# A semaphore for each of sixteen indirect scatters, in place of one for four

## What was changed

Each scatter in flight adds to a semaphore of its own, `s_scat[j][k]`, sixteen in all, where the four scatters of a step shared `s_scat[j]`. VectorE and SyncE, which waited once for the four of a step together, now wait four times, once for each. The instructions of GpSimd are the same but for the semaphore that a scatter names.

```diff
-        s_scat = [sem(f"s_scat{j}") for j in range(J)]
+        s_scat = [[sem(f"s_scat{j}_{k}") for k in range(K)] for j in range(J)]
...
             def load_rows(i, j):
                 if not (isinstance(i, int) and i == 0):
-                    sp.wait_ge(s_scat[j], 16 * K * i)
+                    for k in range(K):
+                        sp.wait_ge(s_scat[j][k], 16 * i)
...
             for j in range(J):
-                sp.wait_ge(s_scat[j], 16 * K * PR)
+                for k in range(K):
+                    sp.wait_ge(s_scat[j][k], 16 * PR)
...
             j = J - 1
-            sp.wait_ge(s_scat[j], 16 * K * (ROUNDS - 1))
+            for k in range(K):
+                sp.wait_ge(s_scat[j][k], 16 * (ROUNDS - 1))
...
             for j in range(J):
-                sp.wait_ge(s_scat[j], 16 * K * ROUNDS if j < J - 1 else 16 * (K * (ROUNDS - 1) + 1))
+                for k in range(K):
+                    sp.wait_ge(s_scat[j][k], 16 * (ROUNDS - 1 if j == J - 1 and k else ROUNDS))
...
                     g.indirect_dma_start(rows_dram[ph], bass.IndirectOffsetOnAxis(pos[0:parts, j, k:k + 1], 0),
-                                         feat[0:parts, j, k, :], None).then_inc(s_scat[j], 16)
+                                         feat[0:parts, j, k, :], None).then_inc(s_scat[j][k], 16)
...
             def to_int(s, j, i):
                 v.wait_ge(s_pick, K * (s + 1))
                 if not (isinstance(i, int) and i == 0):
-                    v.wait_ge(s_scat[j], 16 * K * i)
+                    for k in range(K):
+                        v.wait_ge(s_scat[j][k], 16 * i)
```

## The program it belongs to

```python
row = edge_index[0]                                   # src, unsorted
seg_sum = jax.ops.segment_sum(edge_attr, row, num_segments=N)
seg_max = jax.ops.segment_max(edge_attr, row, num_segments=N)
cnt = jax.ops.segment_sum(jnp.ones((edge_attr.shape[0], 1)), row, num_segments=N)
seg_mean = seg_sum / jnp.maximum(cnt, 1.0)
seg_max = jnp.where(cnt > 0, seg_max, 0.0)
h = jnp.concatenate([seg_sum, seg_max, seg_mean, u[batch]], axis=1)
h = jax.nn.relu(h @ W1 + b1)
out = layernorm(x + h @ W2 + b2)
```

## The kernel as it stood

| | before |
|---|---|
| time, median of 3 | 2769.5 us |
| profiled execution, span | 2771.3 us |
| first and last scatter begin | 141.2 and 2346.8 us |
| GpSimd (POOL) busy | 2058.0 us (74%) |
| of that in the 1661 scatters | 1698.3 us, mean 1022 ns |
| VectorE (DVE) busy | 1584.0 us (57%) |
| TensorE (PE) busy | 1888.7 us (68%) |
| ScalarE (ACT) busy | 1129.3 us (41%) |

### Its profile

How to read it: one execution, slowest core, us unless ns; L and a number is a source line. 1 busy time by engine, 2 the same in 40 slices (tenths; PEclk the granted TensorE clock), 3 DMA queues, 4 the chain that set the end, 5 groups by cost and what they waited for, 6 DMA issues and landing times.

```text
span 2771.3 us, 55304 instructions
## 1 busy us (share of the span) xinstructions
PE 1888.7 (68%) x12948; PEld 1393.0 (50%) x12948; DVE 1584.0 (57%) x7527; ACT 1129.3 (41%) x3242; POOL 2058.0 (74%) x1881
## 2 busy tenths in 40 slices
PE   5877777777777777777777767777788884000088
PEld 4665555555555555655555545555566663000055
DVE  9966555555555444446677766777533331995046
ACT  6854444444444444444444444444444442000022
POOL 2077777777777777777777777777777777998775
PEclk9998888877887777767777778787755555555555
DMA  2000000000001101112122222122211111463122
GB/s 66 0 24 24 24 24 24 25 24 24 24 24 26 25 25 25 25 25 75 31 93 99 74 99 97 52 99 74 75 26 25 25 25 54 188 251 143 25 42 49
DMA packets 141543, 150.99 MB, mean 54 GB/s; under 512 B 50923, under 2 KB 133926, under 8 KB 137382
## 3 DMA queue, kind: packets, MB, share of 16 engines
q1 hardware_dynamic: 81926, 116.52, 12.2%
q0 software_dynamic: 59552, 33.87, 5.6%
HBM read 65.12 MB, written 85.12 MB: 54 GB/s over the span
## 4 chain that ended last, share of the span: by engine, by line
POOL 45%; issue 33%; DMA 8%; PE 6%; DVE 4%; ACT 1%; DVEq 1%; POOLq 1%; ACTq 0%; SPq 0%
POOL sorted_rows L421 39%; POOL gs L463 6%; DMA sorted_rows<-feat,pos 4%; DMA gs<-scanned_rows,ga 3%; DVE cn_hi L518 2%; PE banks L936 1%; PE banks L931 1%; ACT table L1070 1%; PE banks L943 1%; PE banks L910 1%; DMA gs<-scanned_rows,gb 1%; PE banks L920 1%; PE banks L918 1%; DVE picked L603 1%; PE banks L880 1%
## 5 line engine op out<-in xcount | busy, mean ns | idle before, releaser
L421 POOL DMA_INDIRECT sorted_rows<-feat,pos x1661 | 1698.3, 1022 | 606.6 <-issue 486.7
L936 PE MATMUL banks<-table,loTf 128*128 128x98 f32 x3328 | 901.4, 362 | 0.0
L936 PEld LDWEIGHTS banks<-table,loTf 128*128 128x128 f32 x3328 | 690.5, 256 | 0.1
L931 PE MATMUL banks<-oh_hi,oh_lo 128*128 128x98 bf16 x1664 | 442.5, 266 | 248.3 <-ACT table L1070 246.7
L1057 ACT ACTIVATE loT<-banks 128x512 bf16<-128x512 bf16 x416 | 248.5, 597 | 718.1 <-PE banks L910 716.7
L1070 ACT ACTIVATE table<-banks 128x98 f32<-128x98 f32 x1664 | 423.3, 254 | 156.2 <-PE banks L931 148.3
L611 DVE CAST pos<-posf 128x4 int32<-128x4 f32 x416 | 76.2, 183 | 677.9 <-DMA sorted_rows<-feat,pos 671.2
L603 DVE SCALAR_TENSOR_TENSOR picked<-banks,oh_hi 128x98 f32<-128x98 f32 x1664 | 330.1, 254 | 221.7 <-PE banks L937 217.3
L937 PE MATMUL banks<-oh_hi,earlier 128*128 128x98 bf16 x1664 | 443.1, 266 | 0.0
L931 PEld LDWEIGHTS banks<-oh_hi,oh_lo 128*128 128x128 bf16 x1664 | 201.9, 121 | 470.3 <-ACT table L1070 462.9
L1061 ACT ACTIVATE earlier<-banks 128x512 bf16<-128x512 f32 x416 | 248.6, 597 | 336.8 <-PE banks L920 336.3
(11 more groups left out here) (146 smaller groups left out, 2147.4 us busy)
## 6 DMA issues: line engine op xcount, KB each, us to landing
scanned_rows<-sc SPq DMA_DIRECT2D x16, 3328.0 KB, 10.5
xs<-sorted_rows SPq DMA_DIRECT2D x16, 1664.0 KB, 9.2
sorted_rows<-feat,pos POOLq DMA_INDIRECT x1661
feat<-in_edge_attr SPq DMA_DIRECT2D x415, 64.0 KB
out<-xs SPq DMA_DIRECT2D x13, 224.0 KB, 2.5
gs<-scanned_rows,ga POOLq DMA_INDIRECT x98, 2.5
gs<-scanned_rows,gb POOLq DMA_INDIRECT x98, 2.5
sc<-in_src SPq DMA_DIRECT2D x1, 416.0 KB, 3.2
```

What stands on the lines that cost most here:

```text
L421: g.indirect_dma_start(rows_dram[ph], bass.IndirectOffsetOnAxis(pos[0:parts, j, k:k + 1], 0), feat[0:parts, j, k, :], None).then_inc(s_sca ...
L931: mm(C, oh_lo[:, j, :, k], oh_hi[:, j, :, k], start=False, stop=True, skip_group_check=True).then_inc(s_C, 1)
L936: mm(row, loTf[:, j % 2, k, :], table[:, k % 2, :], start=True, stop=False)
```

## Measured

Change in run time: +0.53%.

The changed kernel takes 2783.5 us (median of 4 runs, 2780.1 to 2786.4), against 2769.4 us before (median of 4 runs as well): 1.0053 times as long, interval 1.0039 to 1.0068. It is slower by 14.1 us, outside the range that was given.

What follows compares the result with a forecast made beforehand. GpSimd's issuing of scatters was taken as the bound. Terms: 0 us in the steady state, up to 6 us at the start and in scans, under 1 us for twelve further waits; forecast 2770.5 us, range 2764 to 2781 us.

Steps and rivals of the forecast that it cites:

- GpSimd's issuing bounds the kernel: Where the change acts, GpSimd's issuing of 1661 scatters sets the time, one every 1.33 us, 971 ns of it the scatter.
- Nobody is released earlier, and three more waits a step fit into VectorE's idle time: On VectorE before the conversion: satisfied waits under 0.3 us a step fit into 1.07 us of standing; releases come no earlier.
- Nothing is added to GpSimd's stream, so the sum is 0 us on its path: On GpSimd in the steady state: same scatters with the same waits, so the change costs 0 us.
- The rival: In the scans, VectorE's waits cost 0.15 us each; half of 133 steps delay GpSimd 0.2 us, 13 us; chance 0.17.

## Looking back

### Why the prediction was wrong

**The main cause.** The change made VectorE's conversion to `pos`, and the `oh_lo` operation behind it, later by 0.10 us in one of the four buffers, from 1.17 to 1.27 us after the end of a step's fourth scatter, and by 0.01 to 0.03 us in the other three. VectorE is released by scatters landing, so it runs in step with GpSimd. In 181 of the 416 steps before, and in 215 after, `oh_lo` is running when a step's second scatter begins. That scatter then takes 0.97 us plus the rest of `oh_lo` less about 0.13 us. `oh_lo` held scatters for 31.2 us in all before and for 49.0 us after, part of which others of VectorE's operations gave back. The 1661 scatters took 1708.2 us in place of 1698.3 us, and the last began 10.2 us later. With shared semaphores kept and only this shift made on VectorE, the kernel took 1.0044 times as long as before (1.0031 to 1.0058); with all of the change in and only the shift taken out, 0.9995 times (0.9983 to 1.0007).

**Why it shifted.** Before, VectorE waited with one comparison, which in one buffer sat on the conversion itself (started 0.02 us after the landing) and in the others on an instruction of 0.021 us ahead of it. With four semaphores the last landing is compared in a pair, in an instruction of 0.049 us ahead of the conversion, in all four buffers, and the conversion starts 0.12 us after the landing. The landings did not move.

**"GpSimd's issuing bounds the kernel": right.** The gap of 0.3 us between two scatters stayed, and idle time ahead of scatters was 606.3 us for 606.6 us.

**"Nobody is released earlier, and three more waits a step fit into VectorE's idle time": right for what GpSimd waits for.** Its waits for positions went from 114.7 to 111.0 us and those for features from 5.2 to 6.4 us. Three satisfied waits added on VectorE with nothing else changed gave a ratio of 1.0002. But the waits of the change did delay the conversion by up to 0.10 us, and that GpSimd has steps of positions ahead did not hide this.

**"Nothing is added to GpSimd's stream, so the sum is 0 us on its path": the step that failed.** It took a scatter's duration as given, 971 ns at the median, and called almost all of the rest of the 1.33 us from one scatter to the next the 0.3 us of issue. That leaves 0.06 us a scatter, which it put at nothing. The same row had a maximum of 2157 ns, and the mean was 1022 ns: 87.1 us above 0.97 us in all, set nearly in full by what VectorE was doing when a scatter began (adding up what was left of such an operation, less 0.13 us, at each scatter's start gives 86.2 us). The same instructions with the same waits still took 9.9 us more.

**The rival's number was right by chance, and its cause wrong.** The slower case that the prediction named gave 2784 us, against 2783.5 us measured, from waits of 0.15 us each that VectorE would pass on to GpSimd. No such delay was passed on: six waits and no-operations more a step on VectorE made the kernel before faster, 2731.1 us for 2768.5 us, because `oh_lo` then began behind the scatter's start.

**Not TensorE's clock.** The mean granted clock was 0.699 in the profiled execution of the changed kernel and 0.721 before. But GpSimd waited no longer for positions, and the times don't follow the clock: the changed kernel took 2780.1 us at 0.713, and the kernel before 2767.6 and 2769.4 us at 0.706.

**What stays open.** Of the 14.1 us between the medians the sort accounts for about 10 (10.2 us in the profiled executions). The part after the last scatter was 427.7 us in place of 424.5 us in the two profiled executions. In it one gather at a time stands behind VectorE's scans, 18.8 us for five of the eight held before and 20.1 us for six of the eight held after, so it too goes by how the two engines are aligned. But this part was 421.5 to 427.1 us over the six kernels of the experiments and did not follow the phase of the conversion, the time by which it comes after the fourth scatter's end: it was 426.9 us with the change in full and that time as before. These 3 us are not put down to the change by any run. Open too is how the excess of the scatters is shared out over the sort. While VectorE scans it doesn't follow the conversion's phase: over scatters 841 to 1350 it was 28.4 us before and 32.4 us after, but 34.2 us with the change in full and the phase of before.

The Trainium skill, page "SBUF — State Buffer", section "Who interferes with whom", says that a VectorE instruction with two inputs in SBUF contends with a GpSimd instruction that reads SBUF. Its section "SBUF: two separate sides" says that whichever of the two starts first gets the shared pair of ports for the whole instruction. The first statement agrees with these traces: `oh_lo`, `cn_lo` and the scans held scatters for 0.148, 0.400 and 0.148 us each on average before the change, while `picked`, which has one input in PSUM, held 153 scatters for 0.0 us. By the second an `oh_lo` that comes behind a scatter's start would have to wait for the scatter's end; here it ran inside the scatter, and took 0.45 us for 0.43 us at worst where it began 0.01 us behind. With six no-operations a step added, 104 `oh_lo` began 0.1 to 0.3 us behind a scatter's start and took 0.43 us at the median. The measurement decides: in these traces a scatter stood in `oh_lo`'s way at most around its start.

### What to carry to other kernels

Where two engines release each other in a loop, as here, the last few instructions behind the semaphore set when one starts against the other. A change that is neutral in work and in order can move that by a tenth of a microsecond a step, as it did here, and if the operations of one engine can hold those of the engine that bounds the kernel, a step may pay the difference. So look at the spread of the bounding instruction's duration (here a median of 971 ns and a mean of 1022 ns) and at what the other engine was running when the long ones began, before calling its stream unchanged; then place the conflicting operation behind the start of the instruction that it would hold, which gave 1.3% here for six no-operations a step.

### What the runs showed of the hardware

- An indirect scatter that starts while VectorE is in an operation with two SBUF inputs takes 0.97 us plus the rest of that operation less about 0.13 us: 1.06 us with 0.22 us left, 1.20 us with 0.35 us left. One that starts 0.01 us ahead of it takes 0.97 us.
- Such a hold isn't bounded by one operation: in the last part, gathers that take 0.955 us at the median took up to 20.2 us where VectorE ran scans of two SBUF inputs back to back:

```profile
L463 POOL DMA_INDIRECT gs<-scanned_rows,ga x98: 951/955/20162, 2347.9 to 2617.5; - x98
```

- Where a wait sits counts: on the waiting operation itself the start came 0.02 us after the last landing; behind an instruction with one comparison 0.09 us after it; behind one with a pair 0.12 us after it where the landing was compared first, and 0.08 us where it was compared second.
- Adding to one semaphore from four scatters in flight, or to four semaphores, made no difference to when landings came (1.14 to 1.17 us and 1.14 to 1.15 us after the end of the step's last scatter) nor, with the phase kept, to the time (ratio 0.9995, 0.9983 to 1.0007).
